# Moving the second norm and the gates of a step into the next step, and the next step's first score unit into the tail

### Which function is being tuned?

```python
def _L0_gnn_ref(x, adj, Wq, Wk, Wv, Wo):        # x: (32, 256, 256), NH = 8, DK = 32
    q, k, v = heads(x @ Wq), heads(x @ Wk), heads(x @ Wv)
    scores = jnp.einsum('bhnd,bhmd->bhnm', q, k) / sqrt_dk
    scores = jnp.where(adj.astype(bool)[:, None], scores, -jnp.inf)
    attn = jax.nn.softmax(scores, axis=-1)
    out = jnp.einsum('bhnm,bhmd->bhnd', attn, v)
    return jax.nn.relu(out.transpose(0, 2, 1, 3).reshape(b, n, d)) @ Wo

x = x + _L0_gnn_ref(_layernorm(x, axis=-1), adj, ...)
x = x + _L0_ffn_ref(_layernorm(x, axis=-1), ...)   # begins with gates = einsum('bhnd,hde->bhne', x, gate_w)
x = x + _L1_gnn_ref(adj, _layernorm(x, axis=-1), ...)
x = x + _L1_ffn_ref(_layernorm(x, axis=-1), ...)
```

### Which lines change?

The second norm, its turn, its high and low parts, the gate products and the gates' copy of step i leave the tail. They run among units 0 to 3 of step i + 1, and once more behind the last step. The next step's first score unit, its maxima and its exponentials go into the tail, right behind the turn of the first graph's output; ScalarE copies q and k of the next step ahead of oT. The moments and the norm of the next x move from units 1, 2 and 4, 5 to units 3, 4 and 5, 6. The store of z is issued behind the next loads. GpSimd's mask waits for the last maxima in place of the last output. The first step is taken out of the hardware loop. The functions `scores`, `gate_products`, `outputs`, `row_max1`, `normalise_x1` and `keep_gates` hold the bodies that stood in `first` before.

```diff
-                for g in range(2):
-                    sp.wait_ge(z_ready_m[g].sem, z_ready_m[g].now(i, k2))
+
+            def store_z(i, at, k):
+                for g in range(2):
+                    sp.wait_ge(z_ready[g].sem, z_ready[g].now(at, k))
                     sp.dma_start(tiles(z1_dram[bass.ds((i * 2 + g) * N, N), :]), z[g][:, :, :])\
                         .then_inc(z_stored[g].sem, 16)
...
             with sp.Fori(0, STEPS - 2) as i:
                 store_x1(i)
-                load_next(i + 1, x_kept, z_ready_m, i, adj_used, x_loaded, adj_loaded,
+                load_next(i + 1, x_kept, z_ready, i, 2, adj_used, x_loaded, adj_loaded,
                           lambda b: tiles(x[b]), lambda b: tiles(adj[b]))
+                store_z(i, i + 1, 1)
             store_x1(STEPS - 2)
+            store_z(STEPS - 2, STEPS - 1, 1)
             store_x1(STEPS - 1)
+            store_z(STEPS - 1, STEPS - 1, 2)
...
-                    pool.wait_ge(o_made[g].sem, o_made[g].before(i))
+                    pool.wait_ge(max_ready[g].sem, max_ready[g].before(i))
...
-            def first(i, nxt):
-
-                for k in range(8 + 1):
+            def first_exps(i, k):
+                g, u = k % 2, k // 2
+                act.wait_ge(max_ready[g].sem, max_ready[g].now(i, u + 1))
+                exps(g, u, 4, masked[g], exp_done, i, 4 * u)
+
+            def first(i, prev, nxt):
+
+                for k in range(1, 8 + 1):
                     if k < 8:
-                        g, u = k % 2, k // 2
-                        act.wait_ge(max_ready[g].sem, max_ready[g].now(i, u + 1))
-                        exps(g, u, 4, masked[g], exp_done, i, 4 * u)
+                        first_exps(i, k)
+                    if k == 1 and prev:
+                        for g in range(2):
+                            turned_z(g, z_turned, zT_ready, i, 1)
                     if k == 8 and nxt is not None:
-                        turned_z_hi(0, z_turned_m, zT_ready_m, i)
...
+                        turned_z_hi(0, z_turned, zT_ready, i, 2)
+                    for h in range(2):
+                        n = 2 * (k - 1) + h + 1
+                        act.wait_ge(turn_made.sem, turn_made.now(i, n))
+                        nc.scalar.activation(probsT_hi[(k - 1) % 2][:, 2 * h:2 * h + 2, :, :], turned(h),
+                                             ACT.Copy, scale=PROB_SPLIT).then_inc(turn_kept_a.sem, 1)
                 if nxt is not None:
-                    turned_z_hi(1, z_turned_m, zT_ready_m, i)
+                    turned_z_hi(1, z_turned, zT_ready, i, 2)
+                    keep_qk(nxt, 0)
                 for g in range(2):
                     act.wait_ge(o_turned[g].sem, o_turned[g].now(i))
                     nc.scalar.copy(oT[g][:, :, :], work2(g)).then_inc(oT_ready[g].sem, 1)
                     if g == 0 and nxt is not None:
-                        keep_qk(nxt, 0)
-                k2 = 1 if nxt is None else 2
+                        keep_v_hi(nxt, 0)
                 if nxt is not None:
-                    keep_v_hi(nxt, 0)
-                for g in range(2):
-                    turned_z(g, z_turned_m, zT_ready_m, i, k2)
-                if nxt is not None:
+                    first_exps(nxt, 0)
                     keep_qk(nxt, 1)
                     keep_v_hi(nxt, 1)
 
             for g in range(2):
-                turned_z_hi(g, z_turned, zT_ready, 0)
+                turned_z_hi(g, z_turned, zT_ready, 0, 1)
             for g in range(2):
                 keep_qk(0, g)
                 keep_v_hi(0, g)
-            with act.Fori(0, STEPS - 1) as i:
-                first(i, i + 1)
-            first(STEPS - 1, None)
-
...
+            first_exps(0, 0)
+            first(0, False, 1)
+            with act.Fori(0, STEPS - 2) as i:
+                first(i + 1, True, i + 2)
+            first(STEPS - 1, True, None)
+            for g in range(2):
+                turned_z(g, z_turned, zT_ready, STEPS - 1, 2)
...
+            def scores(i, k):
+                g, u = k % 2, k // 2
+                if u == 0:
+                    pe.wait_ge(q_kept[g].sem, q_kept[g].now(i))
+                    pe.wait_ge(k_kept_a[g].sem, k_kept_a[g].now(i))
+                    pe.wait_ge(k_kept_v[g].sem, k_kept_v[g].now(i))
+                else:
+                    pe.wait_ge(max_ready[g].sem, max_ready[g].now(i, u))
+                t, c = u // KD, u % KD
+                for b in range(2):
+                    ins = nc.tensor.matmul(big[g][:, b, :], qT[g][:, c, t * P:t * P + P],
+                                           kT[g][:, c, 2 * b:2 * b + 2, :], start=True, stop=True)
+                ins.then_inc(scores_made[g].sem, 1)
...
+            def gate_products(g, i, k):
+                pe.wait_ge(zT_lo_ready[g].sem, zT_lo_ready[g].now(i, k))
+                for t in range(NT):
+                    ins = split_product(work[g][:, t * NE:t * NE + NE],
+                                        lambda a, c: (z2T_hi, z2T_lo)[a][g][:, c, t * P:t * P + P],
+                                        lambda b, c: (gw_hi, gw_lo)[b][:, c, :])
+                ins.then_inc(gates_made[g].sem, 1)
+
+            def outputs(g, i):
...
+            def first(i, prev, nxt):
...
-                for k in range(8 + 3):
+                    turn_z(g, z_turned, z_turn(g), z_ready, i, 2)
+
+                for k in range(1, 8 + 3):
                     if k < 8:
-                        scores(k)
+                        scores(i, k)
+                    if k in (1, 2) and prev:
+                        turn_z(k - 1, z_turned, work2(k - 1), z_ready, i, 1)
+                    if k == 3 and prev:
+                        for g in range(2):
+                            gate_products(g, i, 1)
                     if k == 9 and nxt is not None:
                         turn_next_z(1)
                     if 2 <= k <= 9:
                         turn_probs(k - 2)
                     if k == 10 and nxt is not None:
-                        queries_keys(0, zT_lo_ready_m, i)
+                        queries_keys(0, zT_lo_ready, i, 2)
                     if k >= 3:
                         values(k - 3)
                     if k == 8 and nxt is not None:
...
                     pe.wait_ge(o_ready[g].sem, o_ready[g].now(i))
                     transposes(work2(g), o_sb[g]).then_inc(o_turned[g].sem, 1)
                     if g == 0 and nxt is not None:
+                        scores(nxt, 0)
                         for h in range(2):
                             pe.wait_ge(turn_kept_v.sem, turn_kept_v.now(i, 14 + h + 1))
                         new_values(0)
                 for g in range(2):
-                    pe.wait_ge(oT_ready[g].sem, oT_ready[g].now(i))
...
-                k2 = 1 if nxt is None else 2
+                    outputs(g, i)
                 if nxt is not None:
-                    queries_keys(1, zT_lo_ready_m, i)
-                for g in range(2):
-                    turn_z(g, z_turned_m, work2(g), z_ready_m, i, k2)
-                if nxt is not None:
+                    queries_keys(1, zT_lo_ready, i, 2)
                     new_values(1)
-                for g in range(2):
-                    pe.wait_ge(zT_lo_ready_m[g].sem, zT_lo_ready_m[g].now(i, k2))
...
 
...
-            with pe.Fori(0, STEPS - 1) as i:
-                first(i, i + 1)
-            first(STEPS - 1, None)
+            scores(0, 0)
+            first(0, False, 1)
+            with pe.Fori(0, STEPS - 2) as i:
+                first(i + 1, True, i + 2)
+            first(STEPS - 1, True, None)
+            for g in range(2):
+                turn_z(g, z_turned, work2(g), z_ready, STEPS - 1, 2)
+            for g in range(2):
+                gate_products(g, STEPS - 1, 2)
...
+            def row_max1(i, k):
+                g, u = k % 2, k // 2
+                v.wait_ge(scores_made[g].sem, scores_made[g].now(i, u + 1))
+                if u == 0:
+                    v.wait_ge(adj_used[g].sem, adj_used[g].now(i))
+                else:
+                    v.wait_ge(exp_done[g].sem, exp_done[g].now(i, u))
+                apart(v)
+
+                for j in range(HC):
+                    ins = nc.vector.tensor_tensor_reduce(masked[g][:, j, :], big4(g)[:, j, :],
+                                                         mask_nm[g][:, u // KD, :], -1.0, -2 * MASKED,
+                                                         ALU.add, ALU.min, negmax[g][:, u, j:j + 1])
+                ins.then_inc(max_ready[g].sem, 1)
...
+            def normalise_x1(g, i, k):
+                v.wait_ge(rstd_ready_m[g].sem, rstd_ready_m[g].now(i, k))
+                normalise(g, z[g], x1[g], z_ready[g].sem)
+
+            def keep_gates(g, i):
+                v.wait_ge(gates_made[g].sem, gates_made[g].now(i))
+                nc.vector.tensor_scalar(gates[:, bass.ds(i * (2 * NT) + g * NT, NT), :],
```

(128 more changed lines are left out.)

### What did one profiled run look like?

One profiled execution on the slowest core, in us unless ns is written; L12 is line 12 of the kernel. 1 busy time (PEld: TensorE's weight loads), 2 busy tenths in 40 slices (PEclk: granted clock), 3 DMA queues, 4 the chain that ended last, 5 costly groups with the idle time before them and its releaser, 6 DMA issues.

```text
span 2030.8 us, 39876 instructions
## 1 busy us (share of the span) xinstructions
PE 1699.3 (84%) x12992; PEld 1178.9 (58%) x12992; DVE 1519.5 (75%) x4502; ACT 1083.3 (53%) x3060; POOL 459.3 (23%) x376
## 2 busy tenths in 40 slices
PE   5999999999999993036889988898998899889987
PEld 3666666666666662025556655665665556656653
DVE  6888888888888877844776777667767776786776
ACT  3777666666767772005554554465446544554451
POOL 2111111111111111033232223222322232233120
PEclk9999999999999995567999999999999999999998
DMA  2111111111111104011110111011101110111000
GB/s 63 42 41 41 41 41 46 52 63 45 41 41 41 41 22 148 2 49 32 37 36 10 36 41 36 10 36 41 36 10 36 36 41 10 36 36 41 11 6 16
DMA packets 76792, 76.01 MB, mean 37 GB/s; under 512 B 6016, under 2 KB 75656, under 8 KB 76504
## 3 DMA queue, kind: packets, MB, share of 16 engines
q1 hardware_dynamic: 76472, 74.83, 11.5%
q0 software_dynamic: 288, 0.79, 0.1%
HBM read 49.87 MB, written 25.72 MB: 37 GB/s over the span
## 4 chain that ended last, share of the span: by engine, by line
PE 44%; DVE 31%; issue 13%; ACT 9%; POOL 2%; DVEq 1%; DMA 1%; POOLq 0%; SPq 0%; ACTq 0%
PE big L1014 7%; PE big L884 6%; PE big L838 5%; PE work L838 5%; DVE probs L1552 4%; PE turn L899 4%; ACT probs L627 4%; PE big L853 3%; PE work L917 3%; DVE acc L1582 3%; DVE masked L1288 2%; DVE hpre L1669 2%; DVE z L1243 2%; PE turn L853 2%; DVE stats L1233 2%
## 5 line engine op out<-in xcount | busy, mean ns | idle before, releaser
L1582 DVE SCALAR_TENSOR_TENSOR acc<-big,coef_low,acc 128x256 f32<-128x256 f32 x512 | 246.9, 482 | 113.5 <-PE big L1014 102.6
L627 ACT ACTIVATE probs<-masked,negmax 128x256 f32<-128x256 f32 x512 | 253.3, 497 | 65.1 <-DVE negmax L1288 64.5
L884 PE MATMUL big<-kT,qT 128*128 128x512 f32 x512 | 246.1, 608 | 3.5 <-issue 0.7
L1288 DVE CUSTOM_DVE_ANT_0 masked<-big,mask_nm 128x256 f32<-128x256 f32 x512 | 186.5, 420 | 26.3 <-PE big L884 23.7
L838 PE MATMUL work<-xl,probsT 128*128 128x128 f32 (+1 forms) x1280 | 190.3, 303 | 2.4 <-ACT probsT L782 1.5
L1299 DVE SCALAR_TENSOR_TENSOR probsT_lo<-turn,probsT_hi 128x512 f16<-128x512 f32 x256 | 166.0, 685 | 34.8 <-ACT probsT_hi L668 32.4
L838 PEld LDWEIGHTS work<-xl,probsT 128*128 128x128 f32 x1280 | 174.3, 197 | 17.5 <-ACT probsT L782 4.1
L602 POOL TENSOR_TENSOR wide_masked<-wide,mask_ds 128x1024 f32<-128x1024 f32 x64 | 149.9, 2354 | 141.6 <-DVE negmax L1552 111.4
L627 ACT ACTIVATE probs<-probs,negmax 128x256 f32<-128x256 f32 x320 | 158.9, 498 | 35.3 <-DVE negmax L1552 33.7
L899 PEld LDWEIGHTS turn<-ident,probs 128*128 128x128 f32 x1024 | 112.5, 141 | 110.0 <-DVE probsT_lo L1299 65.1
L500 POOL TENSOR_TENSOR rstd<-var,minus_half 128x2 f32<-128x2 f32 x96 | 69.1, 720 | 471.9 <-DVE var L1239 471.8
(11 more groups left out here) (249 smaller groups left out, 3698.3 us busy)
## 6 DMA issues: line engine op xcount, KB each, us to landing
x_in<-in_x_dram SPq DMA_DIRECT2D x32, 256.0 KB, 3.3
adj_in<-in_adj_dram SPq DMA_DIRECT2D x32, 256.0 KB, 3.5
x_dram<-x SPq DMA_DIRECT2D x32, 256.0 KB, 2.2
z_dram<-z SPq DMA_DIRECT2D x32, 256.0 KB, 2.2
z<-z_dram SPq DMA_DIRECT2D x32, 256.0 KB, 3.5
x_in<-x_dram SPq DMA_DIRECT2D x32, 256.0 KB, 3.8
adj_in<-in_adj_t_dram SPq DMA_DIRECT2D x32, 256.0 KB, 4.5
out_dram<-acc SPq DMA_DIRECT2D x32, 256.0 KB, 2.1
```

What stands on the lines that cost most here:

```text
L627: ins = nc.scalar.activation(probs[g][:, j, :], source[:, j, :], ACT.Exp, bias=negmax[g][:, u, j:j + 1], scale=-1.0, accum_out=rowsum[g][: ...
L884: ins = nc.tensor.matmul(big[g][:, b, :], qT[g][:, c, t * P:t * P + P], kT[g][:, c, 2 * b:2 * b + 2, :], start=True, stop=True)
L1288: ins = nc.vector.tensor_tensor_reduce(masked[g][:, j, :], big4(g)[:, j, :], mask_nm[g][:, u // KD, :], -1.0, -2 * MASKED, ALU.add, ALU.mi ...
L1582: ins = nc.vector.scalar_tensor_tensor(out=acc[g][:, t, :], in0=bank[m % 2][:, b * D:b * D + D], scalar=coef_low[g][:, t, 2 * two + b:2 * ...
```

### How fast was the old version?

| | before |
|---|---|
| time, median of 3 | 2030.62 us |
| the profiled execution's own time | 2032.59 us |
| its span in the profile | 2030.8 us |
| TensorE matmul busy | 1699.3 us (84%) |
| VectorE busy | 1519.5 us (75%) |
| ScalarE busy | 1083.3 us (53%) |
| GpSimd busy | 459.3 us (23%) |

### What was expected?

It took TensorE to be nearly full, waiting in the head for VectorE's queue. A tail gain of 1.5 us against a head cost of 2.5 lost 1.0 us a step, 15 times: +14 us, 2044 us, between 2020 and 2060.

### Faster or slower?

| | before | after |
|---|---|---|
| time, median | 2030.45 us | 2058.87 us (2058.19 to 2060.89) |
| the profiled execution's own time | 2032.59 us | 2059.03 us |
| its span in the profile | 2030.8 us | 2057.3 us |
| TensorE matmul busy | 1699.3 us (84%) | 1708.6 us (83%) |
| VectorE busy | 1519.5 us (75%) | 1506.1 us (73%) |

The account below looks back on a forecast made before the run.

Parts of the forecast that it names:

- The change makes two stops, 1.8 and 1.2 us.: In the tail, TensorE's early scores wait 1.8 us for kT; the second sample's scores wait 1.2 us for kT and qT.
- The tail gives 1.5 us, as 10.6 us of TensorE work and 3.0 of stops.: From the first output's turn to the second scores: 13.6 us in place of 15.1, so 1.5 us gained a step.
- The head costs 2.5 us.: In the rest of the step, TensorE waits for VectorE's low parts, making it 2.5 us longer.
- 15 times 1.0 us is the whole loss.: Over the loop: 1.0 us lost a step, 15 times, less a little for the end, +14 us.
- VectorE's longer queue in the head gives the gain back.: In the head, some 2.4 us join a VectorE queue with 1.1 us free in 18, undoing the tail's 1.5 us.
- The rival of the prediction: Early exponentials remove the start-up bubble, the head stays bound by TensorE: 0.7 us won a step, 2020 us; faster: 0.28.

### Why was the prediction right in its direction and wrong in its size?

The main cause of the slowdown is a new stop of TensorE before the early first scores, with the falls of its clock that the stop brings. The scores of the next step, put right behind the turn of the first output, find TensorE idle for 1.89 us in every step, until VectorE has copied kT, the next step's keys. With only these scores moved behind the second output's turn, where kT is ready, the kernel took 2019.8 us in place of 2058.9; with the stop kept and filled by 1.3 us of unused products it took 2048.2 us. In what follows, the tail of a step reaches from the turn of the first output to the start of graph 1's first scores, and the head is the rest.

The prediction said slower, 2044 us, at most 2060; measured were 2058.9 us, 28.4 more than before where it had 14. Its points:

- *The change makes two stops, 1.8 and 1.2 us.* They are 1.89 and 0.47 us. The first was right. The second was sized too large: ScalarE's copies of qT and kT, the last to end, take from 421.20 to 422.85 us, but the values' product covers 1.3 us of it and not 0.6.
- *The tail gives 1.5 us, as 10.6 us of TensorE work and 3.0 of stops.* It gave 1.2: 13.9 us in place of 15.1. That this is so near is partly luck, as the two terms were off in opposite ways: TensorE was busy 11.56 us and idle 2.35.
- *The head costs 2.5 us.* It cost 2.0 (33.5 us in place of 31.5). The sum, 1.0 us lost a step, measured 0.82 (47.43 against 46.61 us), in steps where the clock holds.
- *15 times 1.0 us is the whole loss.* This is the step that failed. The sum has no term for TensorE's clock, which stood at 1.00 in all 14 steps compared in the kernel before. In the changed kernel nine of 14 steps have a stretch at half the clock and are 1.69 us longer, 15.2 us together, more than the 11.5 us that the 0.82 us come to in these steps. So 15 x 0.82 us and nine falls make 27.5 of the 28.4 us. That the idle time makes the falls behind the long stop is shown: with that stop filled all six of them went, and with a 2.3 us stop put into the kernel before, eleven appeared in 14 steps. The other three begin behind TensorE's wait for the gates; what brings those is not shown. The Trainium skill, page "TensorE: Matmul & The Clock Gate", section "A second HAM failure mode: psum-queue depth-cycling", reports of another kernel, whose matmuls cycle through PSUM banks, that short and frequent idle times between groups of matmuls made the clock swing between its two levels; the trace of the changed kernel agrees, with nine falls from 1.00 to 0.50.
- *VectorE's longer queue in the head gives the gain back.* The size was near, the cause was not. The norm and the gates moved alone, with the longest queue of VectorE of all, took 2008.9 us. Of the 2.0 us of the head 1.60 are TensorE's own moved work (the turns of z and the gate products; its busy time there went from 29.67 to 31.27 us). Its idle time went from 1.86 to 2.25 us, so the queue costs at most some 0.4 us. What the prediction booked as the gain, the tail, is mostly the norm's: moved alone it shortens the tail by 3.7 us. The early score unit then takes 2.5 us of that back in the same stretch (13.9 against 11.4 us), nearly all of it the stops, 1.89 + 0.47 us. Without the long stop it still takes 0.8 back (12.2 us). In short, the change joins a move worth -22.3 us (2008.9 against 2031.2) with one that costs 50 us (2058.9 against 2008.9).

The rival of the prediction, 0.7 us won a step with the head bound by TensorE and 2020 us in all, did not happen in the changed kernel. It came near with the scores later in the tail, which won 0.9 us a step and took 2019.8 us.

Two things stay open. With the norm moved alone TensorE waits 2.8 us a step against 3.1 before, but the step is 1.67 us shorter; most of the rest shows as less busy time for the same number of matmuls, 588.9 against 604.0 us over 14 steps (about 5,938 in each), and no run took that apart. And the medians differ by 28.4 us where the spans of the two profiled runs differ by 26.5; the changed kernel's runs vary from 2058.2 to 2060.9 us. The number of falls may vary with them: the run of 2060.9 us had a mean granted clock of 0.943 and the others 0.946 or 0.947, and of the runs with the stop filled the one of 2052.9 us had 0.946 and the others 0.951 or 0.952. Falls were counted in one run of each kernel only, so this isn't shown.

### What carries over to other kernels?

Where an engine is nearly full, ask of each moved instruction what it will find when its turn comes: a product placed right behind the one that feeds it, with a copy on another engine between them, stops the whole queue (1.89 us a step here), while the same product some groups later waited for nothing. On TensorE count such a stop twice, once for its length and once for the clock that may fall behind it (1.69 us a fall here). Then ask what the early work wins at all; here it won nothing even without the long stop. When a change has two parts, time each alone; here one won 22 us and the other lost 50.

### What did the runs show of the hardware that was not expected?

The clock falls for short idle times inside a busy loop. It stayed at 1.00 in 14 steps of the kernel before, whose longest wait is 0.9 us, and with the norm moved alone, where it is 1.3 us. With a stop of 1.89 us in each step it fell behind six of the stops in 14 steps, with 2.3 us behind eleven, and with 0.6 us in the same place behind none. Each fall, from 2.4 to 1.2 GHz (1.00 to 0.50), made its step 1.7 us longer. Unused products put into the stop made the kernel 10.7 us faster. The length of one stop does not decide alone: behind the wait of 0.8 us for the gates three falls began in the changed kernel, three with the stop filled, two in the 14 steps with the scores placed later, and none with the norm moved alone, which has the same wait. What else decides was not tested.
